# Scan weights prepared during token selection, token loads one pair later, values of the maxima pass stored one batch later

## What was changed

All of the scan's constants (`wdT`, `wbcT`, `woutT`, `nlam`, `bdc`, `bo`, `ident`, `sel`) get buffers that live through both blocks and are filled in token selection: the weights are loaded behind the score rows of the first pair, turned by TensorE in two PSUM banks, and copied by ScalarE, three tiles in each of the clips 4 to 12; the softplus of the rates stands at clip 3. GpSimd builds `ident` and `sel` and rearranges `w_hi` ahead of its first scatter. The tokens of pair m + 2 are loaded behind the score rows of pair m, where it was pair m + 3. In the maxima pass the values of batch b - 1 are stored behind the columns of batch b. The two conditions `b + 2 < NB` hold for the same batches as those that they replace.

```diff
-def token_selection(nc, x, gamma, beta, w, b0, score_d, h0):
+def token_selection(nc, x, gamma, beta, w, b0, score_d, h0, loglam, wd, bd, wb, wc, wout, bout, W):
...
+            def weights():
+                sp.dma_start(wd_n[:, :, :], wd.rearrange("(c p) d -> p c d", p=KC)).then_inc(s_w, 16)
+                sp.dma_start(wout_n[:, :, :], wout.rearrange("(c p) d -> p c d", p=KC)).then_inc(s_w, 16)
+                sp.dma_start(wb_n[:, :], wb).then_inc(s_w, 16)
...
-                if m + RP - 1 < NP:
-                    rows(m + RP - 1)
+                if m == 0:
+                    weights()
+                elif m + RP - 2 < NP:
+                    rows(m + RP - 2)
...
+            def softplus_rates():
+                act.wait_ge(s_w, 16 * 11)
+                chain = Steps(act, s_lam)
+                chain.after(act.activation(la[:, :], ll[:, :], ACT.Abs))
+                chain.after(act.activation(la[:, :], la[:, :], ACT.Exp, scale=-1.0))
+                chain.after(act.activation(la[:, :], la[:, :], ACT.Ln, bias=1.0))
+                chain.after(act.activation(ll[:, :], ll[:, :], ACT.Relu))
+
+            def turned(n):
+                act.wait_ge(s_wT, n + 1)
+                if n == 0:
+                    act.activation(W["wdT"][:, :, 0:D], pW[0:KC, 0, 0:2 * D].rearrange("p (c d) -> p c d", c=KT), ACT.Copy)
+                    ins = act.activation(W["wdT"][:, :, D:256],
+                                         pW[0:KC, 0, 0:2 * D].rearrange("p (c d) -> p c d", c=KT)[:, :, NA:D], ACT.Copy)
+                elif n < 3:
+                    c = n - 1
+                    for g in range(3):
+                        act.activation(W["wbcT"][:, c, 32 * g:32 * g + NS], pW[0:KC, n % 2, 0:NS], ACT.Copy)
+                    ins = act.activation(W["wbcT"][:, c, 96:96 + NS], pW[0:KC, n % 2, NS:2 * NS], ACT.Copy)
+                else:
+                    ins = act.activation(W["woutT"][:, n - 3, :], pW[:, n % 2, 0:D], ACT.Copy)
+                ins.then_inc(s_wTc, 1)
...
+                if b == 3:
+                    softplus_rates()
+                if 4 <= b < 4 + NW // 3:
+                    for n in range(3 * (b - 4), 3 * (b - 4) + 3):
+                        turned(n)
...
+            ident, sel = W["ident"], W["sel"]
+            pool.memset(ident[:, :], 0.0).then_inc(s_id0, 1)
+            pool.memset(sel[:, :, :], 0.0).then_inc(s_id0, 1)
...
+            pool.wait_ge(s_w, 16 * 11)
+            for r in range(2):
+                pool.wait_ge(s_id, 7 + r)
+                pool.tensor_copy(w_hi[:, r, :, :].rearrange("p j (t e) -> p (j t) e", t=2),
+                                 wout_n[:, r, :].rearrange("p (d n) -> p n d", n=NS)[:, :, NA:D]).then_inc(s_id, 1)
             last_row = pool.to_reg(T - 1)
...
+        @block.tensor
+        def _(pe):
+            pe.wait_ge(s_id, 9)
+            pe.wait_ge(s_w, 16 * 11)
...
+            for n in range(NW):
+                if n >= 2:
+                    pe.wait_ge(s_wTc, n - 1)
+                bank = pW[:, n % 2, :]
...
+                    u = n - 3
+                    for r in range(2):
+                        rows = w4[:, r, u, 0:NA] if u < NS else w_hi[:, r, u - NS, :]
+                        ins = pe.transpose(bank[:, r * KC:(r + 1) * KC], rows, ident[0:KC, 0:KC])
+                ins.then_inc(s_wT, 1)
...
+            dve.wait_ge(s_lam, 4)
+            v.scalar_tensor_tensor(W["nlam"][:, :], ll[:, :], -1.0, la[:, :], ALU.mult, ALU.subtract)
...
-def ssm(nc, h0, loglam, wd, bd, wb, wc, wout, bout, ct_d, h1):
+def ssm(nc, h0, W, ct_d, h1):
...
@@ attention_inputs @@
-            def store(b, k):
+            def store_columns(b, k):
                 sp.wait_ge(s["xT"], at(b, 1, 1))
                 sp.sem_inc(s_gs, 1)
                 sp.dma_start(xt_d[b], xT[:, k, :, :].rearrange("p c l -> p (c l)")).then_inc(s_o1[k], 16)
+
+            def store_values(b, k):
                 sp.wait_ge(s["vb"], at(b, 2, 2))
                 sp.sem_inc(s_gs, 1)
                 sp.dma_start(v_d[b], vb[:, k, :, :].rearrange("p t d -> p (t d)")).then_inc(s_o2[k], 16)
...
             def turn(b, i, k, last):
-                if not last:
+                if b + 2 < NB:
                     load(b + 2, i + 1, k)
-                store(b, k)
+                store_columns(b, k)
+                if b:
+                    store_values(b - 1, 1 - k)
 
             written_out(NB, turn)
+            store_values(NB - 1, 1)
```

More of the change, by code:

```diff
@@ L79, in rsqrt, with scan_constants @@
         st.after(nc.vector.scalar_tensor_tensor(y, h, 1.5, y, ALU.add, ALU.mult))
-def token_selection(nc, x, gamma, beta, w, b0, score_d, h0):
+NS, NU, NA = 16, 24, 128
+NH = D - NA
+def scan_constants(nc, ctx):
+    sb = lambda name, shape, dt=F32: ctx.enter_context(nc.sbuf_tensor("ab_" + name, shape, dt))
+    return {
+        "ident": sb("ident", [128, 128]), "wdT": sb("wdT", [KC, KT, 256]), "wbcT": sb("wbcT", [KC, KT, 128]),
+        "woutT": sb("woutT", [128, NU, D]), "nlam": sb("nlam", [128, NU]), "bdc": sb("bdc", [128, 2]),
+        "bo": sb("bo", [TP, D]), "sel": sb("sel", [96, NU, 128], BF16),
+    }
+def token_selection(nc, x, gamma, beta, w, b0, score_d, h0, loglam, wd, bd, wb, wc, wout, bout, W):
     P, G = 125, N_IN // 125
@@ L116, in token_selection @@
         s_pre = sem("s_pre")
+        wd_n, wout_n = sb("wd_n", [KC, 2, D]), sb("wout_n", [KC, 2, D * NS])
+        wb_n, wc_n = sb("wb_n", [NS, D]), sb("wc_n", [NS, D])
+        w_hi = sb("w_hi", [KC, 2, NS // 2, 128])
+        ll, la = sb("ll", [128, NU]), sb("la", [128, NU])
+        pW = ctx.enter_context(nc.psum_tensor("a_pW", [128, 2, 512], F32))
+        s_w, s_id0, s_id, s_wT, s_wTc, s_lam = (sem(n) for n in ("s_w", "s_id0", "s_id", "s_wT", "s_wTc", "s_lam"))
+        NW = 1 + 2 + NU
         block = ctx.enter_context(nc.Block())
@@ L121, in _ @@
         def _(sp):
+            def weights():
+                sp.dma_start(wd_n[:, :, :], wd.rearrange("(c p) d -> p c d", p=KC)).then_inc(s_w, 16)
+                sp.dma_start(wout_n[:, :, :], wout.rearrange("(c p) d -> p c d", p=KC)).then_inc(s_w, 16)
+                sp.dma_start(wb_n[:, :], wb).then_inc(s_w, 16)
+                sp.dma_start(wc_n[:, :], wc).then_inc(s_w, 16)
+                sp.dma_start(ll[:, 0:NS], loglam[0:NA, :]).then_inc(s_w, 16)
+                two = loglam[NA:D, :].rearrange("e (j t) -> t e j", t=2)
+                for t in range(2):
+                    sp.dma_start(ll[64 * t:64 * t + 64, NS:NU], two[t], allow_slow_non_contiguous=True).then_inc(s_w, 16)
+                    sp.dma_start(W["bdc"][64 * t:64 * t + 64, 1:2], bd[NA:D].rearrange("(e a) -> e a", a=1)).then_inc(s_w, 16)
+                sp.dma_start(W["bdc"][:, 0:1], bd[0:NA].rearrange("(e a) -> e a", a=1)).then_inc(s_w, 16)
+                sp.dma_start(W["bo"][:, :], bout.rearrange("(a d) -> a d", a=1).broadcast_to([TP, D])).then_inc(s_w, 16)
             def rows(m):
@@ L182, in _ @@
                                base=0, pattern=[[1, G], [-1, N_IN]], channel_multiplier=G).then_inc(s_mask, 1)
+            ident, sel = W["ident"], W["sel"]
+            pool.memset(ident[:, :], 0.0).then_inc(s_id0, 1)
+            pool.memset(sel[:, :, :], 0.0).then_inc(s_id0, 1)
+            pool.memset(W["wbcT"][:, :, :], 0.0).then_inc(s_id0, 1)
+            pool.wait_ge(s_id0, 3)
+            pool.affine_select(out=ident[:, :], in_=ident[:, :], compare_op=ALU.not_equal, fill=1.0, base=0,
+                               pattern=[[-1, 128]], channel_multiplier=1).then_inc(s_id, 1)
+            for g in range(3):
+                pool.wait_ge(s_id, 1 + 2 * g)
+                m = sel[32 * g:32 * g + 32, 0:NS, :]
+                pool.affine_select(out=m, in_=m, compare_op=ALU.not_equal, fill=1.0, base=0,
+                                   pattern=[[-1, NS], [0, 128]], channel_multiplier=1).then_inc(s_id, 1)
+                pool.wait_ge(s_id, 2 + 2 * g)
+                m = sel[32 * g:32 * g + 32, NS:NU, :].rearrange("p j (t e) -> p j t e", t=2)
+                pool.affine_select(out=m, in_=m, compare_op=ALU.not_equal, fill=1.0, base=0,
+                                   pattern=[[-2, NS // 2], [-1, 2], [0, NH]], channel_multiplier=1).then_inc(s_id, 1)
+            pool.wait_ge(s_w, 16 * 11)
[3 more added lines that the diff above has]
+                                 wout_n[:, r, :].rearrange("p (d n) -> p n d", n=NS)[:, :, NA:D]).then_inc(s_id, 1)
             last_row = pool.to_reg(T - 1)
@@ L192, in _ @@
                 pool.wait_ge(s_kept[k], 16 * 2 * G * (NP // RP))
+        @block.tensor
+        def _(pe):
+            pe.wait_ge(s_id, 9)
+            pe.wait_ge(s_w, 16 * 11)
+            ident = W["ident"]
+            w4 = wout_n[:, :, :].rearrange("p c (d n) -> p c n d", n=NS)
+            for n in range(NW):
+                if n >= 2:
+                    pe.wait_ge(s_wTc, n - 1)
+                bank = pW[:, n % 2, :]
+                if n == 0:
+                    for c in range(KT):
```

(38 more changed lines are left out.)

## What the kernel has to compute

```python
# token selection
xn = (x - mu) * jax.lax.rsqrt(var + LN_EPS) * gamma + beta
scores = jnp.einsum('bnd,d->bn', xn, w) + b[0]
_, idx = jax.lax.top_k(scores, int(N * KEEP_RATIO))
x_kept = jnp.take_along_axis(x, idx[..., None], axis=1)
# scan, on the normalized kept tokens
lam = softplus(log_lambda)                          # (192, 16)
delta = softplus(jnp.einsum('bld,ed->ble', x, Wd) + bd)
Bt = jnp.einsum('bld,nd->bln', x, WB)
Ct = jnp.einsum('bld,nd->bln', x, WC)
A_d = jnp.exp(-delta[..., None] * lam)
B_d = delta[..., None] * Bt[:, :, None, :]
h = a * h + b ; y = h * c                           # over the tokens
out = jnp.einsum('blk,dk->bld', flat, Wout) + bout
# attention: every quantization needs one maximum over the whole tensor first
scale = jnp.maximum(jnp.max(jnp.abs(x)) / 127, 1e-08)
qkv = jnp.einsum('bnc,oc->bno', fake_quant(x), fake_quant(w_qkv)) + b_qkv
```

## Baseline

| | us |
|---|---|
| time before, median of 3 runs | 4611.72 (4611.13 to 4617.62) |
| the profiled execution's own time | 4606.7 |
| its span in the trace | 4605.0 |
| TensorE busy | 3655.4 (79% of the span) |
| VectorE busy | 3458.5 (75%) |
| ScalarE busy | 2558.1 (56%) |
| GpSimd busy | 1784.9 (39%) |
| mean granted TensorE clock | 0.815 of full speed |

### One profiled run, no edit

One profiled execution on the slowest core, in us unless ns is written; L12 is line 12 of the kernel. 1 busy time (PEld: TensorE's weight loads), 2 busy tenths in 40 slices (PEclk: granted clock), 3 DMA queues, 4 the chain that ended last, 5 costly groups with the idle time before them and its releaser, 6 DMA issues. The chain is left out here.

```text
span 4605.0 us, 72550 instructions
## 1 busy us (share of the span) xinstructions
PE 3655.4 (79%) x23492; PEld 2806.7 (61%) x23540; DVE 3458.5 (75%) x6558; ACT 2558.1 (56%) x5030; POOL 1784.9 (39%) x2216
## 2 busy tenths in 40 slices
PE   0049999999399999999995668888688853459999
PEld 0039999999399999999994421111122223449999
DVE  6838888889477777777766679999777754865555
ACT  4625555554244444444443579999788852434343
POOL 4647777777143443444330012222100012444443
PEclk9999999999699999999996655555555555559999
DMA  3235454554422222222223690000122235444332
GB/s 98 86 86 141 129 152 138 142 137 121 110 82 88 87 76 71 76 83 87 85 85 100 200 344 24 30 24 23 49 71 71 71 119 172 126 122 124 123 112 89
DMA packets 293421, 478.49 MB, mean 104 GB/s; under 512 B 47690, under 2 KB 226010, under 8 KB 282206
## 3 DMA queue, kind: packets, MB, share of 16 engines
q1 hardware_dynamic: 271646, 448.77, 31.4%
q0 software_dynamic: 20480, 25.87, 1.9%
q10 hardware_dynamic: 1024, 0.54, 0.0%
HBM read 347.60 MB, written 136.51 MB: 105 GB/s over the span
## 5 line engine op out<-in xcount | busy, mean ns | idle before, releaser
L1086 POOL TENSOR_TENSOR c_ap<-c_ac,c_ap 128x420 fp32r<-128x420 f32 x340 | 428.2, 1260 | 743.8 <-ACT c_ap L1245 743.4
L693 PE MATMUL b_pA<-b_woutT,b_ys 128*105 128x192 f32 x3840 | 690.2, 327 | 1.2 <-ACT b_ho L579 0.4
L693 PEld LDWEIGHTS b_pA<-b_woutT,b_ys 128*105 128x105 f32 x3840 | 611.2, 171 | 12.2 <-ACT b_ho L579 3.9
L491 POOL TENSOR_TENSOR b_ys<-b_hs,b_cb 128x525 f32<-128x525 f32 x384 | 506.5, 1319 | 222.7 <-DVE b_hs L776 178.1
L1965 DVE TENSOR_REDUCE g_raw<-g_pS 128x1 f32<-128x525 f32 x816 | 549.2, 703 | 31.1 <-PE g_pS L1920 29.8
L1941 ACT ACTIVATE g_pS<-g_pS,g_stt 128x525 f32<-128x525 f32 x816 | 553.3, 777 | 19.5 <-POOL g_stt L1894 18.6
L1920 PE MATMUL g_pS<-g_qk 16*128 16x262 bf16 (+1 forms) x1536 | 461.6, 408 | 93.1 <-ACT g_pS L1941 35.6
L776 DVE TENSOR_TENSOR_SCAN b_hs<-b_ae,b_pB 128x525 f32<-128x525 f32 x384 | 479.2, 1248 | 39.7 <-ACT b_ae L606 5.1
L1245 ACT ACTIVATE c_ap<-c_ac 128x420 fp32r<-128x420 f32 x340 | 189.3, 557 | 570.1 <-DVE c_ac L1412 568.4
L1154 PE MATMUL c_pD<-cw_wd,c_ap 128*105 128x192 f32 x4080 | 438.1, 257 | 27.5 <-POOL c_ap L1086 27.5
L1154 PEld LDWEIGHTS c_pD<-cw_wd,c_ap 128*105 128x105 f32 x4080 | 423.6, 172 | 51.5 <-POOL c_ap L1086 38.4
(11 more groups left out here) (386 smaller groups left out, 8132.9 us busy)
## 6 DMA issues: line engine op xcount, KB each, us to landing
b_cb<-dram_ct SPq DMA_DIRECT2D x64, 1050.0 KB
c_wb<-dram_wt SPq DMA_DIRECT2D x60, 840.0 KB, 9.7
b_cb<-dram_ct SPq DMA_DIRECT2D x64, 525.0 KB
dram_slots<-g_empty SPq DMA_DIRECT2D x32, 772.0 KB
c_wb<-dram_wt SPq DMA_DIRECT2D x20, 1050.0 KB, 6.3
o_xr<-dram_slots SPq DMA_DIRECT2D x64, 258.0 KB, 4.9
dram_qk<-f_qk SPq DMA_DIRECT2D x16, 787.5 KB
g_qk<-dram_qk SPq DMA_DIRECT2D x16, 787.5 KB, 4.4
```

The costliest lines, as they stand in the source:

```text
L491: pool.tensor_tensor(ys[:, u % RING, :], hs[:, u % RING, :], cb[:, g % 3, u % GU, :], ALU.mult).then_inc(s["ys"], 1)
L693: ins = pe.matmul(into, ys[:, u % RING, t * TP:(t + 1) * TP], woutT[:, u % NU, :], start=(u == 0 and t % 2 == 0), stop=(u % NU == NU - 1), ...
L1086: nc.gpsimd.tensor_tensor(ap[LO][:, r, :], ac[:, r, :], ap[HI][:, r, :].bitcast(F32), ALU.subtract)\
```

## Expected

The prediction took the weight preparation standing alone before the scan to bound most of the gain. Its sum: 4611.7 − 29 (before the scan) − 7 (maxima pass), token selection 0, = 4575.7 us; predicted 4576, range 4562 to 4590.

## Measured

New time over old: 0.9856, so faster.

The changed kernel takes 4545.01 us (median of 4 runs, 4544.72 to 4554.54) against 4613.49 us before: a ratio of 0.9856, with a 95% interval of 0.9845 to 0.9868, or 61 to 72 us.

A forecast was written before the change was run, and what follows sets the result against it.

The forecast's parts named there:

- In front of the scan, 29 us: Before the scan's first transposes: weight preparation moves into token selection, so transposes start at about 264.5 us, 29 us earlier.
- The maxima pass, half a microsecond per batch: Maxima pass: issuing the next token load before the value store spares VectorE about half a microsecond in 14 batches, 7 us.
- the balance at 0: Token selection: later token loads shorten VectorE's 13.9 us wait for score rows, weights and GpSimd's work lengthen it; net 0.
- The strongest way to the other side: Token selection: weights delay score rows and scatters, 6 us in each of 8 pairs, 48 us, kernel 4624 us; slower given 0.03.
- ScalarE's copies hidden: Token selection: ScalarE's 34 small copies, some 13 us, mostly hidden in its 54.2 us wait for VectorE's products.

## Afterwards

### Why the prediction was wrong

The kernel gained 68 us by the medians and 61.6 by the profiled executions, where 36 were forecast; the time, 4545 us, lies below the range of 4562 to 4590. The main cause of the measured gain is the weight preparation that left the front of the scan: from the block's first transfer to the first transposes 35.7 us became 6.3, which is 29.4 of the 61.6. The maxima pass gave 20.6 and token selection 9.0.

By the profiled executions the forecast fell 25.6 us short. Two of its terms failed: the maxima pass, put at 7 us (13.6 short), and token selection, put at 0 (9.0 short). The term in front of the scan is off by 0.4, and 2.6 us lie elsewhere.

- **In front of the scan, 29 us: right.** The prediction took the transposes to begin 6.8 us behind the block's start, by a load of 4 us and one normalization of 2.30 (these add up to 6.3); it was 6.3. With the preparation in front of the scan this stretch took 35.7 us with the old order of the token loads and 35.9 with the new one; with the preparation moved away it took 6.7 and 6.3.
- **The maxima pass, half a microsecond per batch: right in mechanism, wrong in size, the larger miss.** The prediction said that a token load issued earlier would spare VectorE a wait. VectorE's wait for the tokens was 26.7 us over 14 batches, and 5.8 us, once, after the change: 20.9 us, or 1.5 per batch. A batch went from 8.1 to 6.7 us, so the term is 20.6 us, not 7. The estimate was made without the row of the tokens' tile, which names that wait. The row that it did quote, TensorE's 46.8 us, is a wait for the VectorE instructions that read the values out of PSUM, and those stood behind VectorE's own wait for tokens. With the values stored in their old place the wait was 26.5 us again and the kernel took 4568.5 us; with only the loads issued a batch earlier, the values left where they were, the kernel before went to 4586.0 us and the batch to 6.7 us. So it is the load's place behind the value store's wait, and not the store, that cost the time.
- **Token selection, "the balance at 0": wrong.** The prediction set 13.9 us of waits for score rows against the weights' transfers and GpSimd's extra work, gave these no price, and let the two cancel. The same row showed 25.3 us of idle time in front of VectorE's comparisons, 11.0 of it put down to "issue"; only the 8.1 at the first pair had another cause. With the later token loads as the only change the scan's block began 17.0 us earlier: the 17.2 us of waits behind the first pair were nearly all to be had. Against that the weights cost 8.0 us with the new order of loads (block start 240.7 without them, 248.7 with them), so 9.0 remained. The price is paid once, at the first pair. VectorE's comparisons begin 4.8 us later (47.35 and 52.12 us): the first score rows are asked for 0.6 us later, but among 2.4 MB of weights they take 12.4 us to arrive instead of 8.2. And two comparisons took 2.63 and 2.61 us instead of 1.00 while GpSimd rearranged a weight, another 3.2 us. After that every pair took 23.5 us with and without the weights.
- **The strongest way to the other side** was that the weights delay score rows and scatters pair after pair, 48 us in all. With the token loads put back in their old place it showed its true size: the scan's block began 13.5 us later than in the kernel before, and the whole kernel took 4567.2 us, 22 more than the changed one. The new order of loads is what kept the delay from being handed on.
- **ScalarE's copies hidden: right.** The 24 copies of `woutT`, of 34 in all, took 0.31 us each (34 times the 0.348 us that the prediction quoted is 11.8 us, not 13), and ScalarE still waited 66.7 us for products.

The terms as measured: −29.4 in front of the scan, −17.0 for the later token loads, +8.0 for the weights in token selection, −20.6 in the maxima pass: −59.0 of 61.6. Of the remaining 2.6, 2.1 lie between the scan's last store and the maxima pass, where nothing was changed; that stretch took 1285.3 to 1287.4 us in the six profiled executions, so no cause in the change is shown for it.

### What to carry to other kernels

In a queue that issues in order, a transfer that waits holds up all behind it. Look at what each load waits for and what stands behind it, and for a load that can only go when the work that needs it is done. Here one load was moved back, behind a store that was ready, and one forward, ahead of a store that had to wait: 17 us and 21 us, without one instruction of arithmetic less.

Idle time named "issue" in front of a group may be the same wait as the one with a name beside it; price a wait by the idle time of the group, less what another cause explains, and ask the trace for the tile that is loaded, not only for the one that is stored.

Work moved into a stage with idle engines is charged where it meets the stage's queue and its start, not by its busy time: the weights' 8 us were first score rows that arrived late and two comparisons held up beside GpSimd, and ScalarE's copies cost nothing that showed.

### What the runs showed of the hardware

The issue of a 5.9 KB store took 4.7 to 5.9 us on its queue when it came within 0.6 us of token loads of 562 KB each, 1.2 to 1.4 us when it came 4.1 to 4.7 us behind them, and 0.26 to 0.34 us everywhere else, 5.1 us or more behind them (all six runs). The trace shows the time, not its reason.

VectorE's instructions with two inputs in SBUF were slowed while GpSimd worked. In the changed kernel the first product of token selection took 3.53 us instead of 2.56 beside GpSimd's selects, and two comparisons 2.63 and 2.61 us instead of 1.00 beside the copies with which it rearranged a weight, while reductions of one operand kept their 0.35 us beside the selects:

```profile
61.45 5.18 POOL L267 COPY a_w_hi<-a_wout_n 96x1024 f32<-96x1024 f32 x2 [38.82 <-DMA ab_bo<-in_L_attn_bout_dram]
62.26 2.63 DVE L361 SCALAR_TENSOR_TENSOR a_junk<-a_srow,a_sc,a_order 125x750 bf16<-125x750 f32 x1
64.82 2.61 DVE L361 SCALAR_TENSOR_TENSOR a_junk<-a_srow,a_sc,a_order 125x750 bf16<-125x750 f32 x1
```

The Trainium skill, page "SBUF — State Buffer", section "SBUF: two separate sides", says that VectorE and GpSimd share a pair of ports as an exclusive lock, held for a whole instruction, and that a VectorE instruction with two SBUF inputs needs it when the GpSimd instruction reads SBUF. The trace agrees with these numbers: an addition of two 125x1 tiles, 0.16 us in the kernel before, began here at 20.20 us and took 1.14 us, until the select that had begun at 19.34 us ended.
